# Layer 1 of a two-layer Fourier convolution: S with three copies made in place, and the tile in memory read back in the mixing

### What does this kernel compute?

```python
# x: (8, 256, 256, 64) f32; one sample for each core
x = x + silu(irfft2(low 16 x 16 modes of rfft2(gn(x)) * fw0, fw1) + gn(x) @ W_res + b_res)   # layer 0

def _L1_conv_ref(x, conv, skip_kernel, skip_bias):
    w = conv[0] + 1j * conv[1]
    x_ft = jnp.fft.rfftn(x, axes=(-3, -2))
    x_ft_trunc = x_ft[..., :MODES, :MODES, :]                 # MODES = 16
    out_trunc = jnp.einsum('bxyi,xyio->bxyo', x_ft_trunc, w)
    out_ft = jnp.zeros(x_ft.shape[:-1] + (WIDTH,), dtype=x_ft.dtype)
    out_ft = out_ft.at[..., :MODES, :MODES, :].set(out_trunc)
    spectral = jnp.fft.irfftn(out_ft, s=spatial, axes=(-3, -2))
    return spectral + x @ skip_kernel + skip_bias

x = x + _L1_conv_ref(_gn(x), L1_conv_conv, L1_conv_skip_kernel, L1_conv_skip_bias)           # layer 1
```

### What was edited?

S is now made in 16 passes of 64 columns. In a pass three row groups of the array compute the same quarter (0, later 1), so that the three copies come out in place on partitions 0 to 95 with the mask picking high or low; the fourth group computes a compact quarter (3, later 2) on partitions 96 to 127, which three DMAs each bring to its three copies: six DMAs in all. The first eight passes and four more run before the sums, the last four after the first two units. The eighth tile is read back in the mixing, into the ring of x^T (xts), which is free then; the output buffers, now four, lie in other places, two of them in S_high, so that units 1 and 3 wait for the copies.

```diff
--- before.py
+++ after.py
@@ -119,7 +119,7 @@
 
     mask = np.zeros((P, MASKS))
     mask[33:66, 1] = 1
-    mask[31:62, 2] = 1
+    mask[32:64, 2] = mask[96:, 2] = 1
     mask[np.arange(P), 4 + np.arange(P) // 32] = 1
     mask[0:C, 8] = mask[C:, 9] = 1
     for layer in range(2):
@@ -585,10 +585,13 @@
 
+        def x1_tile(st):
+            return tiles[:, SLOT1[st]] if st < SLOTS else xts_flat.rearrange("p (b n) -> p b n", b=HB)
         def turn_tile(j):
 
             st, half, hb, part = j // SCH, j // 4 % 2, j // 2 % 2, j % 2
-            block = tiles[:, SLOT1[st], hb, 2 * CH * half + CH * part:2 * CH * half + CH * part + CH]
+            block = x1_tile(st)[:, hb, 2 * CH * half + CH * part:2 * CH * half + CH * part + CH]
             return nc.vector.transpose(block, block)
 
@@ -890,6 +893,12 @@
                         sp.dma_start(Rt[:, :, :, :], tab_r[1]).then_inc(tables, 16)
                     else:
                         sp.dma_start(G16[:, :], tab_g[1]).then_inc(tables, 16)
+                        sp.wait_ge(prod, 4)
+                        for st in range(SLOTS, MSTEPS):
+                            w0 = MW * (st - SLOTS)
+                            sp.dma_start(x1_tile(st).rearrange("p b (w c) -> p b w c", c=C),
+                                         x1d[:, w0:w0 + MW, :].rearrange("(b p) w c -> p b w c", b=HB)).then_inc(x1_loaded, 16)
                     if layer == 0:
 
                         for st in range(FIRST_SLOTS, SLOTS):
@@ -1173,23 +1182,32 @@
                 def sem(name):
                     return c.enter_context(nc.semaphore(f"{name}_2"))
 
-                BR, OU, LAG = 8, 3, 4
+                BR, OU, LAG = 8, 4, 4
+                COMPACT, SPREAD_AT = (3, 2), (0, 10)
                 QUARTER = W // 4 * C
                 S16 = sb("S16", [P, W, C], F16)
-                high16, low16 = (sb(name, [P, W // 4, C], F16) for name in ("S_high", "S_low"))
+                Sh = sb("S_high", [P, 2, W // 4, C], F16)
                 Q16, Qf = rows_room[0:3 * R2, 0:C * KR].rearrange("p (c k) -> p c k", c=C), rows32(KR)
                 Wq = Wskip[:, :].rearrange("p (k c) -> p k c", c=C)
-                done = [*parts_of(xts_flat, 2, UNIT), rows_flat[:, 0:UNIT]]
+                spread_from = [Sh[:, q].rearrange("p w c -> p (w c)").bitcast(F32) for q in range(2)]
+                done = [rows_flat[:, 0:UNIT], spread_from[0], rows_room[:, 0:2 * UNIT].bitcast(F32), spread_from[1]]
                 Rp = [c.enter_context(nc.psum_tensor(f"Rp{j}_2", [P, CH], F32)) for j in range(BR)]
-                loaded = [sem(f"x1_loaded{s}") for s in range(SLOTS)]
                 stored = [sem(f"out_stored{s}") for s in range(OU)]
                 high, low, third = sem("rows_high"), sem("rows_low"), sem("third_rows")
                 s_ready, sh_ready, s_done = sem("s_ready"), sem("s_high_ready"), sem("s_done")
-                s_in = [sem(f"s_quarter_in{a}") for a in range(4)]
+                s_in = {a: sem(f"s_quarter_in{a}") for a in COMPACT}
                 z_ready, out_act, out_dve = sem("sum_ready"), sem("out_by_act"), sem("out_by_dve")
                 UC = NCH // UNITS
                 SB = CH // (W // 4)
+                PASSES = C // SB
+                def s_needed(g):
+                    return PASSES * (1 + g // (NCH // 4))
+                def s_bank(n):
+                    return (n if n < PASSES else UC + n % UC if n < PASSES + UC else n % UC)
 
                 def by_dve(g):
                     return g // UC >= UNITS // 2 and g % UC == 1 or g == NCH - 1
@@ -1207,32 +1225,41 @@
                     u, quadrant = g // UC, g % UC
                     eng.wait_ge(z_ready, g + 1)
                     wait_past(eng, stored[u % OU], 16 * (u // OU))
+                    if g == 0:
+                        eng.wait_ge(low, QG)
+                    elif g in (UC, 3 * UC):
+                        eng.wait_ge(s_done, PASSES * (1 + g // (3 * UC)))
+                        eng.wait_ge(s_in[COMPACT[g // (3 * UC)]], 16 * 3)
+                    elif g == 2 * UC:
+                        eng.wait_ge(s_ready, 2 * PASSES)
                     to = done[u % OU].rearrange("p (w b q h) -> p q (w b) h", w=8, b=HB, q=4)[:, quadrant]
                     return to, Rp[g % BR][:, :].rearrange("p (n h) -> p n h", h=32)
 
-                def s_of(rows, n):
-                    return rows[:, :, SB * n:SB * n + SB]
+                def s_of(n):
+                    q, o = n // PASSES, SB * (n % PASSES)
+                    return S16[:, W // 4 * q:W // 4 * q + W // 4, o:o + SB], Sh[:, q, :, o:o + SB]
 
                 def s_sums(n):
 
-                    return Rp[n][:, :].rearrange("p (o w) -> p w o", o=SB)
+                    return Rp[s_bank(n)][:, :].rearrange("p (o w) -> p w o", o=SB)
                 block = c.enter_context(nc.Block())
 
                 @block.sync
                 def _(sp):
-                    def spread(a, copy, rows):
-                        sp.dma_start(S16[R2 * copy:R2 * copy + R2].rearrange("p w c -> p (w c)")[:, QUARTER * a:QUARTER * a + QUARTER],
-                                     rows[R2 * a:R2 * a + R2].rearrange("p w c -> p (w c)")).then_inc(s_in[a], 16)
-                    def load(st):
-                        sp.wait_ge(z_ready, SCH * (SLOT1.index(SLOT1[st]) + 1))
-                        w0 = MW * (st - SLOTS)
-                        sp.dma_start(tiles[:, SLOT1[st]].rearrange("p b (w c) -> p b w c", c=C),
-                                     x1d[:, w0:w0 + MW, :].rearrange("(b p) w c -> p b w c", b=HB)).then_inc(loaded[SLOT1[st]], 16)
+                    def spread(q):
+                        to = [S16[R2 * copy:R2 * copy + R2].rearrange("p w c -> p (w c)")[:, QUARTER * COMPACT[q]:QUARTER * COMPACT[q] + QUARTER]
+                              for copy in range(3)]
+                        high = Sh[3 * R2:, q].rearrange("p w c -> p (w c)")
+                        sp.wait_ge(sh_ready, PASSES * (q + 1))
+                        sp.dma_start(to[0], high).then_inc(s_in[COMPACT[q]], 16)
+                        sp.dma_start(to[2], high).then_inc(s_in[COMPACT[q]], 16)
+                        sp.wait_ge(s_done, PASSES * (q + 1))
+                        sp.dma_start(to[1], S16[3 * R2:].rearrange("p w c -> p (w c)")[:, QUARTER * q:QUARTER * q + QUARTER])\
+                            .then_inc(s_in[COMPACT[q]], 16)
 
                     def store(u):
                         to = out[UNITS // MSTEPS * COLUMNS1[u * UC // SCH] + u % HB]
@@ -1240,15 +1267,8 @@
                             wait_out(sp, g)
                         sp.dma_start(to, done[u % OU]).then_inc(stored[u % OU], 16)
 
-                    sp.wait_ge(sh_ready, C // SB)
-                    for a in (0, 1, 3, 2):
-                        spread(a, 0, high16)
-                        spread(a, 2, high16)
-                        if a == 0:
-                            sp.wait_ge(s_done, C // SB)
-                        spread(a, 1, low16)
-                    todo = [(SCH * (SLOT1.index(SLOT1[st]) + 1), load, st) for st in range(SLOTS, MSTEPS)]
-                    todo += [(UC * (u + 1) + 3, store, u) for u in range(UNITS)]
+                    todo = [(UC * (u + 1) + 3, store, u) for u in range(UNITS)]
+                    todo += [(SPREAD_AT[q], spread, q) for q in range(2)]
                     for _, transfer, i in sorted(todo, key=lambda item: item[0]):
                         transfer(i)
                     for s in range(OU):
@@ -1260,8 +1280,9 @@
 
                         for u in range(SB):
                             for a in range(4):
-                                last = nc.tensor.matmul(Rp[n][R2 * a:R2 * a + R2, W // 4 * u:W // 4 * u + W // 4],
-                                                        Q16[:, SB * n + u, :], D16[:, W // 4 * a:W // 4 * a + W // 4],
+                                from_ = W // 4 * (n // PASSES if a < 3 else COMPACT[n // PASSES])
+                                last = nc.tensor.matmul(Rp[s_bank(n)][R2 * a:R2 * a + R2, W // 4 * u:W // 4 * u + W // 4],
+                                                        Q16[:, SB * (n % PASSES) + u, :], D16[:, from_:from_ + W // 4],
                                                         start=u == 0, stop=u == SB - 1)
                         return last
 
@@ -1270,7 +1291,7 @@
                         for k in range(2):
                             for quadrant in range(4):
                                 rows = slice(32 * quadrant, 32 * quadrant + 32)
-                                xv = tiles[rows, SLOT1[u // HB]].rearrange("p b (n w two k h) -> p n two k w b h",
+                                xv = x1_tile(u // HB)[rows].rearrange("p b (n w two k h) -> p n two k w b h",
                                                                            n=2, w=8, two=2, k=2)[:, u % HB]
                                 for odd in range(2):
                                     last = nc.tensor.matmul(
```

(84 more changed lines are left out.)

### What does the profiler show before the change?

The page is one execution under the profiler, slowest core; times in us unless marked ns, Lnnn a source line. Parts: engine busy times, 40 slices in busy tenths (PEclk is TensorE's granted clock), DMA queues, the critical chain, the costliest instruction groups (busy, mean ns, idle before and its releaser), DMA issues. The chain is left out here.

```text
span 350.9 us, 7634 instructions; the slowest of 8 cores (342.2 to 350.9 us)
## 1 busy us (share of the span) xinstructions
PE 269.8 (77%) x3004; PEld 169.4 (48%) x3004; DVE 221.4 (63%) x753; ACT 161.3 (46%) x283; POOL 90.1 (26%) x94
## 2 busy tenths in 40 slices
PE   0467865864977599999989999968785792669990
PEld 0112511541443499987858877825443361235550
DVE  0078849967311590467889499897778999003951
ACT  1022512441312495877855644553557181157661
POOL 0000000004000016867859779850202000000000
PEclk9999989995898858999999999985997698559997
DMA  7997999999999983699886877382340599988997
GB/s 188 315 327 264 274 344 316 345 344 333 331 346 330 347 316 108 189 262 287 245 298 179 296 254 219 136 253 109 92 163 3 120 209 238 333 348 325 341 342 271
DMA packets 14807, 90.71 MB, mean 258 GB/s; under 512 B 2004, under 2 KB 2612, under 8 KB 6964
## 3 DMA queue, kind: packets, MB, share of 16 engines
q1 hardware_dynamic: 14772, 90.23, 79.5%
HBM read 68.20 MB, written 18.87 MB: 248 GB/s over the span
## 5 line engine op out<-in xcount | busy, mean ns | idle before, releaser
L1137 POOL TENSOR_TENSOR tiles<-tiles,act_out 128x512 f32<-128x512 f32 x64 | 80.4, 1272 | 26.3 <-ACT act_out L1098 25.7
L1025 PE MATMUL Rp<-Wskip,xts 128*128 128x128 f32 x512 | 71.5, 284 | 4.7 <-PEq L600 3.0
L1025 PEld LDWEIGHTS Rp<-Wskip,xts 128*128 128x128 f32 x512 | 68.6, 198 | 9.0 <-issue 3.6
L227 DVE BATCH_NORM_STATS2 bst<-tiles 128x6 f32<-128x64 f32 (+1 forms) x352 | 57.3, 241 | 8.8 <-POOL tiles L1137 8.7
L227 DVE BATCH_NORM_STATS2 rows<-tiles 128x6 f32<-128x256 f32 x128 | 42.2, 411 | 26.2 <-DMA tiles<-in_x 26.2
L180 PE MATMUL Yp<-tiles,tab 128*64 128x512 f32 x128 | 33.5, 671 | 25.8 <-DMA Rt<-in_tab_r 13.3
L1098 ACT ACTIVATE act_out<-Rp,itau 128x512 f32<-128x512 f32 x64 | 43.7, 684 | 19.9 <-PE Rp L1037 18.4
L592 DVE STREAM_TRANSPOSE tiles<-tiles 128x512 f32<-128x512 f32 x64 | 39.4, 675 | 0.8 <-PEq L600 0.8
L1330 ACT ACTIVATE xts<-Rp,itau 128x512 f32<-128x512 f32 x38 | 23.1, 690 | 32.2 <-DMA out<-xts 20.9
L1276 PE MATMUL Rp<-tiles,Wskip 32*64 32x512 f32 x512 | 36.6, 690 | 0.0
L180 PEld LDWEIGHTS Yp<-tiles,tab 128*64 128x64 f32 x128 | 9.4, 152 | 48.3 <-DMA tiles<-in_x 18.0
(11 more groups left out here) (167 smaller groups left out, 303.5 us busy)
## 6 DMA issues: line engine op xcount, KB each, us to landing
tiles<-in_x SPq DMA_DIRECT2D x11, 2048.0 KB, 18.9
xts<-in_xt SPq DMA_DIRECT2D x32, 512.0 KB, 5.6
out<-xts SPq DMA_DIRECT2D x11, 1024.0 KB, 7.3
tiles<-in_fw SPq DMA_DIRECT2D x4, 2048.0 KB, 19.2
more_weights_ahead<-in_fw SPq DMA_DIRECT2D x3, 2048.0 KB, 35.4
S<-in_conv SPq DMA_DIRECT2D x6, 1024.0 KB, 8.0
out<-rows SPq DMA_DIRECT2D x5, 1024.0 KB, 6.8
xts<-in_fw SPq DMA_DIRECT2D x1, 2048.0 KB, 16.8
```

Source lines behind the costliest of these rows:

```text
L227: return nc.vector.bn_stats(bst[:, st, g, :], tiles.rearrange("p t b (w c) -> p (t b w) c", c=C)[:, :, 2 * g:2 * g + 2])
L1025: last = nc.tensor.matmul(Rp[ch % BR][:, P * i:P * i + P], xts[:, u % XT, P * wp:P * wp + P], Wskip[:, :], start=i == 0, stop=False)
L1137: nc.gpsimd.tensor_tensor(chunk(ch), chunk(ch), act_out[:, ch % AO, :], ALU.add).then_inc(x1_ready, 1)
```

### How long did it take before?

| what | us |
|---|---|
| median of 3 runs (351.96 to 352.43) | 352.2 |
| the profiled execution | 352.73 |
| its span, slowest core | 350.9 |
| spans of the 8 cores | 342.2 to 350.9 |

### What was expected?

The DMA engines bound the last stage of layer 1; a last landing near 336.5 us against 343.18 us before gave 6.7 us, less 1.0 us for TensorE, 5.7 us. Predicted time 346.5 us, range 343.0 to 350.0 us.

### Faster or slower?

Faster: a run takes 1.5% less time than it did.

The kernel after the change takes 346.23 us (median of 4 runs, 345.78 to 348.29), against 352.08 us before it beside those runs: a ratio of 0.9854, 95% interval 0.9818 to 0.989. The profiled execution took 346.52 us, its span is 344.7 us, the spans of the cores lie between 333.9 and 344.7 us.

What follows compares the result with a forecast made beforehand.

Steps and rivals of the forecast that it cites:

- The stage was bound by the DMA engines before.: Last stage of layer 1: DMA share near one from the first sums at 280.51 us on.
- 14.7 us of transfers leave the stage: Last stage of layer 1: 2.1 MB read-back (7.2 us) and six 256 KB copies (7.5 us) removed, not all on the path.
- First sums near 277 us, store 0 near 281 us.: Start of the last stage: quarter 0 lies in place, so sums start near 277 us, store 0 near 281 us.
- A gap of 4 to 6 us in the DMA engines before store 1: Last stage: second spread, queued before store 1, waits for the last S passes near 287 us; 4 to 6 us idle DMA.
- From there 15 stores at 343 GB/s to a last landing at 336.5 us: End of the last stage: after 287 us, 3.7 us of copies and 45.8 us of stores, landing near 336.5 us.
- 1 us given back for TensorE: Last stage: 1 us off the gain for TensorE at a lower clock and eight more S passes; 6.7 becomes 5.7 us.
- The 343.18 us that it was set against: End of the last stage before the change: last landing taken as 335.88 + 7.30 = 343.18 us.
- the 6.7 us that the transfers were taken to be worth: Last stage: gain before the deduction for TensorE, last landing near 336.5 us against 343.18 us before.
- TensorE as the next limit: Last stage: TensorE needs 2.94 us for a unit against 3.06 us of DMA, and falls behind at a clock below one.
- The way to the slow side: Read-back delays mixing's last weights, stores 1 to 3 held past 295 us, TensorE paces: 354 us; slower by over 0.2%: 0.05.

### Why was the prediction right?

It said 346.5 us, from 352.2, and the kernel takes 346.2, from 352.1. The main cause of the measured gain is the one it named: before the change the first half of the last stage was held up by saturated DMA engines, and the change takes transfers out of it. What this cost is seen on TensorE: on every core it stood still twice while ScalarE waited for output buffers that slow stores still held, in all 9.5 to 12.4 us between its first spectral sums and its end (6.3 and 5.9 us the two stops on the slowest core); after the change it stands still for 3.2 to 3.7 us there and has no long stop. Its last product ended 7.4 us earlier on the mean of the cores (68.0 us after the start of the stage, not 75.4), and the stage became 7.3 us shorter (76.1, not 83.4). Shown by removal: with the 2.1 MB read-back moved into the mixing and nothing else but the places of the output buffers changed, one of the two stops went and the kernel took 344.4 us, 0.9823 of before, where the whole change gives 0.9854 and, run again, 0.9871. With a fourth buffer alone it took 352.8 us, 1.0041 of before, so buffers alone were not the lack. Point by point:

- **The stage was bound by the DMA engines before.** Right for its first half, up to about 310 us. ScalarE waited 24.3 us in it for stores to free buffers and TensorE 12.4 us for ScalarE; after the change neither waits for a store. From 310 us on it was too broad: TensorE ran from its last stop at 309.80 us to its end at 342.1 us without a gap on the slowest core, and on die 0 at a clock of 0.81 with a DMA share of 0.81 to 0.86 from 320 to 330 us. But the stores stood close behind: on the slowest core the last outputs still waited for the landing of a store at 343.18 us.
- **14.7 us of transfers leave the stage (7.2 for the read-back, 7.5 for six of the copies).** The bytes are right, the terms are not additive. With S in place and four buffers, the read-back still in the stage, the ratio was 0.9881; with the read-back moved alone, 0.9823; with both, 0.9854 and 0.9871. Either part by itself yields most of the gain, as either takes away most of the time that TensorE stood still (4.2 and 5.0 us left of 10.4, and 3.3 with both). The forecast counted both terms in full in its last landing.
- **First sums near 277 us, store 0 near 281 us.** Measured on the slowest core, whose stage began at 265.88 us in both profiles: 278.53 and 282.57 us. Each is about 1.5 us late; the last rows and S halves pass through VectorE one after the other (4.21, then 4.88 us).
- **A gap of 4 to 6 us in the DMA engines before store 1, at the second group of copies.** The gap is there (a DMA share of 0.30 from 281 to 290 us, the copies issued at 289.77 us, not 287). It costs nothing that could be measured: with store 1 put ahead of those copies, 6 us earlier, the kernel took 345.6 us against 345.2 us.
- **From there 15 stores at 343 GB/s to a last landing at 336.5 us, with 1 us given back for TensorE.** This step failed in two ways, and that the sum still came out is in part luck. The 343.18 us that it was set against was not the last landing of before but that of the store whose buffer the last unit needed; the last store was issued at 344.77 us. And after the change the stores do not set the pace on the slowest core: TensorE needs 1.16 + 2.30 = 3.46 us for a unit at a clock of 0.81, not 2.94 us, the DMA share is 0.78, and the last store is issued only at 339.30 us. For the 12 units from 4 to 15, 3.46 instead of the 3.06 us of a store are up to 4.8 us, where 1 us was set aside. An error the other way made up for it: on the die at full clock the stage fell by 83.9 - 74.8 = 9.1 us, more than the 6.7 us that the transfers were taken to be worth; on the die at 0.81 it fell by 82.9 - 77.4 = 5.5 us. Part of what the DMA wait had cost before was TensorE's: after its waits of 6.3 and 5.9 us it worked at a granted clock of 0.50 for a while, 3.7 us for the skip products of a unit instead of 1.9.
- **TensorE as the next limit.** Right, and narrower than thought. On both dies it runs without a wait for a store after the change, at 3.46 us for a unit on die 0 and 2.94 on die 1, where the DMA share reaches 1.01 near the end. With half of the skip products left out TensorE ended 7.4 us earlier, but the stage only 1.9 us, since the DMA share went back to 1.01; the kernel took 344.8 us (0.9813 of before), and the interval of that ratio (0.9755 to 0.9872) overlaps that of the change, so only the profiles show the gain.
- **The way to the slow side: late weights, stores 1 to 3 held past 295 us, TensorE at a lower clock.** The weights were not late (the last stage begins at 263.0 and 263.2 us on the mean of the cores). Stores 1, 2 and 3 went at 291.77, 296.66 and 299.96 us. The lower clock did come, on die 0, and the stage was still 5.5 us shorter there.

The unit's pace is best followed on TensorE. On the slowest cores (core 7 of die 1 before, core 1 of die 0 after) the sums of unit 7 began at 315.65 us before and at 307.59 us after, 8.1 us earlier; TensorE ended at 342.1 and 337.8 us, 4.3 us apart. So 3.8 us were given back by then: before, these units ran at full clock, 2.94 us apart; after, at 0.81, 3.46 us apart. The rest of the 6.2 us of the profiles lies behind TensorE's end, 8.8 us before and 6.9 us after. That rest belongs to these two cores: on the mean of the eight it is 8.0 us before and 8.1 after.

From 300 to 325 us the clock went by die in both profiles of the change: cores 0 to 3 at 0.81, cores 4 to 7 at 1.00, TensorE busy 24.88 to 25.00 of 25 us on each. The Trainium skill, page "TensorE: Matmul & The Clock Gate", section "Seeing it yourself", describes a limiter of the peak current that takes a whole die to 13/16 of its clock once three of its cores run dense matmuls. 13/16 is the 0.81 of the trace, and die 0 agrees; die 1, equally dense at 1.00, does not. Nor did the clock always go by die: with the read-back moved alone, cores 4 and 5 had 1.00 and cores 6 and 7 of the same die 0.86. What decides it stays open.

What also stays open: whether S in place gains or costs anything once the read-back is in the mixing. Both ratios of the change (0.9854, 0.9871) lie in the interval of the read-back alone (0.9823, 0.9768 to 0.9878), and the two kernels did not run side by side. S in place needs eight more passes of S products on TensorE, ScalarE and VectorE, and the sums of unit 5 begin 34.8 us after the start of the stage with it (core 1) and 32.4 us without (core 0 of the kernel with the read-back moved alone), which would be its price; no run separated this from the clock.

### What carries over to other kernels?

When a stage is saturated by one resource, price each removal against the next limit, not against the first alone: two removals of 7 us of transfers each were worth 6 us together here, and 6 and 4 us by themselves. Look at where the engine that does the work stands still: here it ended 7.4 us earlier with the change, and 7.1 us of that time it had stood still before. Take the pace of that next limit at the clock that the profile grants on the slower die while all cores are busy, not at the best clock seen in a window in which the engine had been waiting. And before a last landing is used as the end of a sum, look whether the chain of waits shows the last store or one that only frees a buffer.

### What did the runs show of the hardware?

- From 300 to 325 us the granted clock differed by die at the same load: 0.81 on all four cores of die 0 and 1.00 on die 1 in both profiles of the change and in the one with store 1 first. The stage was 2.4 us longer on die 0 (77.3 against 74.9 us over the two profiles of the change). In the profile with the read-back moved alone two cores of die 1 had 1.00 and the six others 0.83 to 0.86, so the split is not always by die.
- A 2 MB read-back issued in the mixing, behind the last weights, landed 12.6 us after its issue and left the end of the mixing where it was, at 263.2 us on the mean of the eight cores against 263.0 us before.
- A 1 MB store landed within 9.0 us on every core of the kernel after; before, where the first stores shared the DMA engines with the read-back and the last copies, the longest took 15.0 to 18.5 us.
- From 300 to 325 us, where nearly all transfers are stores, with all eight cores at it, a core reached 343 to 366 GB/s at a DMA share of 0.99 to 1.02 (355 at 1.01 with a fourth buffer, 343 at 1.01 with half of the skip products). The Trainium skill, page "HBM Reference", section "Specifications (TRN2)", has about 358 GB/s for a core as its share; the trace agrees within 5%.
